# Order of ScalarE's copies and TensorE's slot products where attention ends, in a decoder layer

### What does this kernel compute?

```python
x = _layernorm(x + _L0_attn_ref(x, ...))          # causal attention, 16 heads of 16
x = _layernorm(x + _L0_xattn_ref(x, ctx_1024, ...))
x = _layernorm(x + _L0_ffn_ref(x, ...))           # 16 experts of 64, top 4

# inside _L0_xattn_ref:
Pn = rmsnorm(P, input_norm_w)
k_proj, v_proj = Pn @ Wk.T, Pn @ Wv.T
for _ in range(3):
    sn = rmsnorm(slots, slot_norm_w)
    scores = einsum('bkd,bmd->bkm', sn @ Wq.T, k_proj) * SCALE
    attn = softmax(scores, axis=-2)
    attn = attn / (sum(attn, axis=-1, keepdims=True) + EPS)
    updates = einsum('bkm,bmd->bkd', attn, v_proj)
    slots = gru_cell(updates, slots, ...)
```

### What was edited?

ScalarE: the copy of the context's high part for batch 0 moves from the end of quad 28 to quad 29, behind the copy of the sums of heads of batch 6; the squares of batch 0's text move from quad 29 to quad 30, behind the first group of values; the second copy of the sums of heads of batch 7 moves from quad 33 to the head of the list of quad 32. TensorE: at quad 36 the slot products "hn" of the GRU's candidate come ahead of the totals.

```diff
--- before.py
+++ after.py
@@ -960,17 +960,16 @@
                     context_squares(-1, 0)
                 elif quad == QUADS - 6:
                     context_squares(-1, 1)
-                elif quad == QUADS - 4:
-                    context_text_hi(-1, 0, True)
                 elif quad == QUADS - 3:
                     copy(slots_hl[:, 0, HI, :, :], next_text(-1, 0)).then_inc(sl_hi, 1)
                     context_keys_hi(-1, 0, True)
-                    act.activation(sq[:, :, :], next_text(-1, 0), ACT.Square).then_inc(sq_ok, 1)
                 elif quad == QUADS - 2:
                     context_values_hi(-1, 0, 0, True)
+                    act.activation(sq[:, :, :], next_text(-1, 0), ACT.Square).then_inc(sq_ok, 1)
                 elif quad == QUADS - 1:
                     context_values_hi(-1, 0, 1, True)
                 elif quad == QUADS:
+                    heads_out(B - 1, 1)
                     context_values_hi(-1, 0, 2, True)
                     context_text_hi(-1, 1, True)
                     copy(slots_hl[:, 1, HI, :, :], next_text(-1, 1)).then_inc(sl_hi, 1)
@@ -1038,7 +1037,7 @@
                         keys_hi(2 * period + 2, BESIDE_BANK["k", 2 * period + 2, 0])
                     elif key == (0, 2) and 2 <= 2 * period + 3 < B:
                         keys_hi(2 * period + 3, BESIDE_BANK["k", 2 * period + 3, 0])
-                    elif key == (1, 0) and 0 <= 2 * period - 1 < B:
+                    elif key == (1, 0) and 0 <= 2 * period - 1 < B - 1:
                         heads_out(2 * period - 1, 1)
                     elif key == (2, 2) and 0 <= 2 * period - 1 < B:
                         heads_hi(2 * period - 1)
@@ -1053,6 +1052,8 @@
                             text_hi(piece)
                     elif key == (5, 0) and 0 <= 2 * period < B:
                         heads_out(2 * period, 1)
+                        if quad == QUADS - 3:
+                            context_text_hi(-1, 0, True)
                     elif key == (5, 1) and 2 <= period + 2 < PAIRS:
                         text_hi(2 * (period + 2) + 1)
                     elif key == (6, 1) and 2 <= 2 * period + 4 < B:
@@ -2041,8 +2042,8 @@
                     context_values_of(-1, 1, 1, True)
                     state(-1, UNITS, ("z",), True)
                 elif quad == QUADS + 4:
+                    state(-1, UNITS, ("hn",), True)
                     totals(-1, UNITS, True)
-                    state(-1, UNITS, ("hn",), True)
                 elif quad == QUADS + 5:
                     context_values_of(-1, 1, 2, True)
```

### What did one profiled run look like?

The page is one execution under the profiler, slowest core; times in us unless marked ns, Lnnn a source line. Parts: engine busy times, 40 slices in busy tenths (PEclk is TensorE's granted clock), DMA queues, the critical chain, the costliest instruction groups (busy, mean ns, idle before and its releaser), DMA issues.

```text
span 651.4 us, 13981 instructions
## 1 busy us (share of the span) xinstructions
PE 619.9 (95%) x5064; PEld 564.7 (87%) x5080; DVE 491.0 (75%) x1037; ACT 326.6 (50%) x734; POOL 229.1 (35%) x276
## 2 busy tenths in 40 slices
PE   8989999999989899999999999999999997999996
PEld 7767777787779899999999999999999986999995
DVE  4565677677746888979888798887998988667653
ACT  5434555555764456573555745566465644131220
POOL 9603435243453431332313323133222115161542
PEclk9799999999999999999999999999999999899999
DMA  9545567365200400000000000000000000132250
GB/s 314 156 131 173 154 190 210 108 202 175 62 18 1 162 2 2 17 18 1 0 0 16 16 0 0 0 0 0 0 2 2 1 1 1 51 115 85 81 162 33
DMA packets 31710, 43.34 MB, mean 67 GB/s; under 512 B 3408, under 2 KB 19248, under 8 KB 31664
## 3 DMA queue, kind: packets, MB, share of 16 engines
q1 hardware_dynamic: 31392, 42.47, 20.9%
q10 hardware_dynamic: 272, 0.26, 0.1%
HBM read 29.39 MB, written 13.21 MB: 65 GB/s over the span
## 4 chain that ended last, share of the span: by engine, by line
PE 65%; DVE 14%; issue 13%; POOL 4%; ACT 3%; another core or an unknown queue 0%; DVEq 0%; POOLq 0%; ACTq 0%
PE bank L449 28%; PE bank L2172 11%; PE bank L1984 4%; PE bank L1884 3%; POOL hid_hl L797 3%; PE bank L1842 2%; PE bank L1849 2%; PE bank L1865 2%; PE bank L457 2%; PE bank L2001 2%; PE bank L1970 1%; PE bank L1869 1%; PE bank L1851 1%; DVE attn L1380 1%; PE bank L1993 1%
## 5 line engine op out<-in xcount | busy, mean ns | idle before, releaser
L449 PE MATMUL bank<-slots_hl,whhT_hl 128*128 128x256 f32 x864 | 113.2, 284 | 0.0
L449 PEld LDWEIGHTS bank<-slots_hl,whhT_hl 128*128 128x128 f32 x864 | 105.7, 188 | 2.4 <-ACT gate_z L1101 1.0
L2172 PE MATMUL bank<-attn_hl,vg_hl 128*128 128x256 f32 x864 | 105.5, 280 | 0.2
L2172 PEld LDWEIGHTS bank<-attn_hl,vg_hl 128*128 128x128 f32 x864 | 100.7, 188 | 4.4 <-ACT attn_hl L811 3.9
L1290 DVE TENSOR_REDUCE neg_max<-bank 128x2 f32<-128x512 f32 (+1 forms) x96 | 65.5, 690 | 42.1 <-PE bank L1851 28.5
L867 ACT ACTIVATE pT<-bank 128x512 f32<-128x512 f32 x96 | 56.9, 598 | 44.5 <-PE bank L1865 29.0
L688 POOL TENSOR_TENSOR sq<-sq 128x256 f32<-128x256 f32 x24 | 18.1, 754 | 170.5 <-ACT sq L1086 130.2
L674 POOL TENSOR_SCALAR_AFFINE_SELECT pT<-pT 128x512 f32<-128x512 f32 x64 | 40.4, 636 | 100.6 <-ACT pT L867 100.6
L449 PE MATMUL bank<-values_hl,hid_hl 128*128 128x256 f32 x384 | 49.4, 287 | 0.3 <-DVE x L1560 0.3
L797 POOL TENSOR_TENSOR hid_hl<-hid,hid_hl 128x512 fp32r<-128x512 f32 x32 | 40.9, 1303 | 24.7 <-ACT hid_hl L811 24.6
L449 PE MATMUL bank<-x2T_hl,keys_hl 128*128 128x256 f32 x384 | 48.6, 284 | 0.0
(11 more groups left out here) (216 smaller groups left out, 1300.6 us busy)
## 6 DMA issues: line engine op xcount, KB each, us to landing
gate_rows<-gate_mem SPq DMA_DIRECT2D x48, 128.0 KB, 3.0
q_rows<-q_hl SPq DMA_DIRECT2D x21, 256.0 KB, 2.8
k_rows<-k_hl SPq DMA_DIRECT2D x21, 256.0 KB, 2.6
q_op<-q_rows SPq DMA_DIRECT2D x28, 192.0 KB, 3.2
k_op<-k_rows SPq DMA_DIRECT2D x14, 384.0 KB, 4.4
x_in<-in_x_dram SPq DMA_DIRECT2D x8, 256.0 KB, 3.1
c_in<-in_ctx_dram SPq DMA_DIRECT2D x8, 256.0 KB, 2.8
out_dram<-y_out SPq DMA_DIRECT2D x8, 256.0 KB, 2.7
```

The costliest lines, as they stand in the source:

```text
L449: mm = pe.matmul(dst, left(a), right(b), start=first and n == 0, stop=last and n == 2, skip_group_check=True)
L2172: mm = pe.matmul(halves(b)[:, m, :], vg_hl[:, j, v_part, 3 * t + r, q:q + P], attn_hl[:, j, at_part, t, :], start=n == 2 and a + m + t == ...
```

### How fast was the old version?

| | |
|---|---|
| median of 3 runs | 652.57 us |
| the profiled execution's own time | 653.15 us |
| its span in the profile | 651.4 us |
| PE busy | 619.9 us (95%) |
| DVE busy | 491.0 us (75%) |
| ACT busy | 326.6 us (50%) |
| POOL busy | 229.1 us (35%) |
| chain that ended last | PE 65%, DVE 14%, issue 13%, POOL 4%, ACT 3% |

### What did the forecast say?

TensorE was taken to set the pace, with short gaps waiting for ScalarE or VectorE; the gain is what these give back. 0.7 + 0.6 - 0.3 + 0.2 + 0.3 = 1.5 us, giving 651.1 us, range 648.8 to 652.9.

### Did it help?

The kernel needs nearly the same time, 0.45% less.

With the change the kernel takes 649.14 us in the median of 13 runs (647.65 to 651.48); before it is 652.57 us. The ratio is 0.9955, with a 95% interval of 0.9939 to 0.9972: 0.45% faster, or 2.9 us of 652.57 (1.8 to 4.0); the two medians lie 3.4 us apart. The profiled execution took 648.94 us with a span of 647.2 us, 4.2 us under the one before.

The account below looks back on a forecast made before the run.

Parts of the forecast that it names:

- a change within 0.5%: Whole kernel's time: within 0.5% of before, chance 0.79; faster by over 0.5% 0.16, slower by over 0.5% 0.05.
- The sum: Whole change: 0.7 + 0.6 - 0.3 + 0.2 + 0.3 = 1.5 us gained, passed on to the end.
- The sums of batch 6 ahead of the context's high part: Last batches' attention: TensorE's 0.71 us wait before transposing the sums nearly all goes, 0.7 us gained.
- The squares one group later: Exponentials TensorE waited 1.04 us for: 0.6 us gained, 0.3 us given back at the last group's exponentials.
- The sums of batch 7 first: Ahead of other context copies: removes a 0.53 us wait, but division queues behind VectorE's normalization; 0.2 us counted.
- The candidate's slot products ahead of the totals: First slot unit: fills TensorE's 0.99 us wait; weights come from VectorE, so 0.3 us from ScalarE being free sooner.
- a delay of 0.1 to 0.2 us: First slot unit: the later totals' result delays VectorE, busy normalizing until 214.33 us, by 0.1 to 0.2 us.

Follow-up runs that it names:

- the second, of the same two kernels: Changed kernel run once more, unedited, against the kernel before: 650.44 us against 651.76 us, ratio 0.9965 (0.9943 to 0.9987).

### Why was the prediction right, and what it left out?

- **The direction and the range were right.** 651.1 us with 648.8 to 652.9 us was forecast; 649.14 us came out, and likeliest was a change within 0.5%, which the ratio of 0.9955 just is. The middle was 2 us too high, and 649.14 us lies only 0.3 us inside the range. The main cause of the gain is the one forecast: at the end of attention TensorE waited for copies that ScalarE had queued behind less urgent work, and the new order gives back 1.44 us. That is read over the edited stretch, from TensorE's transposes of batch 0's context in quad 28 to the totals' product of the second slot unit: 45.14 us before, 43.70 us with the change, 43.74 us in a second trace of the change, and 45.12 us in a second trace of the kernel before. The sum said 1.5 us. That it came so close is in part luck: of its four steps two were a little small and two too large.
- **The sums of batch 6 ahead of the context's high part: 0.7 us forecast, 0.81 us measured**, with that move made alone (44.33 us over the stretch, where it was 45.14 us). TensorE's wait of 0.71 us for the sums is gone, and the high part still comes in time for the keys.
- **The squares one group later: 0.6 us less 0.3 us given back forecast.** With all of ScalarE's moves the stretch gained 1.07 us, 0.26 us more than with the first move alone. That is put down to the squares, as batch 7's copy alone gained nothing; a kernel with the squares moved alone was not made. The trace fits: of TensorE's wait of 1.04 us for the exponentials 0.71 us were left with the first move alone and 0.19 us with all of them, so the squares gave 0.52 us there, and about half went again, with a new wait of 0.21 us one group on.
- **The sums of batch 7 first: 0.2 us forecast, nothing measured.** This step failed, in its size. With this move alone the stretch took 45.15 us where it was 45.14 us. TensorE came to the transposes of the sums 0.65 us sooner and then waited 0.45 us for y_nat (the heads divided by their sums), which VectorE can divide only behind a normalization that waits 2.37 us for GpSimd, and GpSimd for a ScalarE copy that did not move. The prediction had seen this chain and still granted a fifth of a microsecond.
- **The candidate's slot products ahead of the totals: 0.3 us of 0.99 us forecast, 0.36 us measured.** With this swap alone the stretch took 44.78 us. TensorE gained 1.43 us at the product behind the totals and kept 0.37 us at the product with the attention weights, as those come from VectorE: totals, a reciprocal of 1.75 us, two multiplications, then ScalarE's copy. What is left is ScalarE being free sooner, as forecast: its copy of the weights started 0.41 us behind VectorE's end before and 0.03 us with the swap. VectorE was busy with a normalization until it read the totals, and it read them no later than before (within 0.01 us), where a delay of 0.1 to 0.2 us was forecast. Behind all stands that each of these engines works through its list in order; the Trainium skill says so for ScalarE, VectorE and GpSimd (PSUM — Partial Sum Buffer, Engine vs sequencer instructions: their queues are strict first in, first out), and the trace of the change agrees: the division at 200.12 us sits behind the normalization at 199.47 us though its sums had been ready since the transposes ended at 197.7 us.
- **What the forecast left out is TensorE's clock.** The first comparison showed 2.9 us (1.8 to 4.0), the second, of the same two kernels, 2.3 us (0.8 to 3.7), and the edited stretch accounts for 1.4 us. At equal mean granted clock the change is 1.5 us faster (1.1 to 2.0, by a straight line through 73 executions), and its executions had 1.4 thousandths more clock, worth 1.0 us at the line's 0.7 us for each thousandth. In the two profiled executions 2.21 us lay ahead of everything edited: before, the clock stood at 1.2 GHz for some 7 us from 18 us of the span on, and after for some 3.5 us from 19 us on. A kernel with batch 7's copy moved alone also started 2.3 us early in its trace, and it was not faster (652.44 us against 651.76 us). So the early start is not time that the change saves by its waits.
- **What stays open:** why the change's executions had the higher clock. Chance alone is unlikely: the three sets of executions with all of ScalarE's moves had a mean clock of 0.9930 to 0.9935, the six without them 0.9907 to 0.9921. The early start is one candidate, and the evidence on it is divided. All four traces of kernels with batch 7's copy moved have a short first fall of the clock (some 3.5 us) and start 2.1 to 2.3 us early at the edited stretch; all four without it have a long one (some 7 us, in the kernel with the swap alone from 26 us on and not from 18 us), which speaks for a tie to the program. Against it speaks that the ten executions with that copy moved alone had the lowest mean clock of all, 0.9907, and none above 0.993, where the change reached 0.995 or more in 8 of 23. That is weaker than it looks, as the kernel before, run beside those ten, did not get above 0.994 in 19 executions. No kernel was made that tells what in the program it is.

### What carries over to other kernels?

Before a wait is booked as a gain, follow the engine that waits to its next wait and ask whether that one hangs on the moved work: of 1.43 us that TensorE gained by the swap 0.37 us were left, of 0.65 us by batch 7's copy none. Copies that feed the pacing engine go first, and helpers that only a later stage reads (squares, high parts) fill in behind them. When single microseconds are compared, measure a stretch between two instructions around the edit, and sort executions by their granted clock, before believing a difference of two spans.

### What did the hardware show that was not expected?

TensorE's granted clock is either full or half in these traces, and where it falls can change the end by as much as the edit did. The Trainium skill states the two levels of 2.4 and 1.2 GHz and nothing between (TensorE: Matmul & The Clock Gate, What's actually happening); the windows here agree, with 1.00 and 0.50 and mixtures only where a window holds an edge. Before, in the experts, the clock fell at 553.8 us; the timeline shows TensorE waiting 2.61 us for VectorE shortly ahead of it and then 24 products:

```profile
552.16 0.86 PE L449 MATMUL bank<-x2T_hl,eselT_hl 128*16 128x256 f32 x6 [2.61 <-DVE x2T_hl L1228]
...
553.58 4.62 PE L449 MATMUL bank<-values_hl,hid_hl 128*128 128x256 f32 x24 [0.32 <-DVE x L1560]
...
558.12 0.29 PE L2139 MATMUL bank<-ident,logT 16*128 16x16 f32 x2
```

With ScalarE's moves alone the same wait came, of 2.60 us, and the clock did not fall:

```profile
549.18 0.85 PE L449 MATMUL bank<-x2T_hl,eselT_hl 128*16 128x256 f32 x6 [2.60 <-DVE x2T_hl L1229]
...
550.59 3.09 PE L449 MATMUL bank<-values_hl,hid_hl 128*128 128x256 f32 x24 [0.32 <-DVE x L1561]
...
553.61 0.29 PE L2140 MATMUL bank<-ident,logT 16*128 16x16 f32 x2
```

```profile
552.00:558.00 6.00, 6.00 (x52) 5.66 (x51) 3.49 (x17) 0.60 (x3) 1.16 (x1) 1.00 0.02 4
```

The same 24 products took 4.62 us there and 3.09 us here, 1.53 us apart. With the whole change the fall came at 548.1 us, while TensorE was still in its wait (until 548.69 us), and was over at 551.5 us, early in the 24 products, which took 3.52 us. In the second trace of the same kernel it came at 550.7 us, and they took 4.62 us. From the start of the router's product to the logits' transposes it is 5.96 us before, 4.43 us without a fall, 5.11 us in the first and 5.97 us in the second trace of the change. So an equal wait need not bring an equal fall, the fall can move from one execution of a kernel to the next, and it costs what TensorE has to do while it lasts. Some of the 4.2 us between the two profiled spans is this: with the change, TensorE was 3.47 us early at the router's product (552.16 us before, 548.69 us after) and 4.32 us at the logits' transposes (558.12 and 553.80 us), with the 24 products between them. That is 0.85 us of the 4.2 us, beside 2.21 us ahead of the edited stretch and 1.44 us in it.
